# Experts' outputs computed by token instead of by feature, and first scores moved within the embedding

## The diff under test

`outputs` now takes gelu's results as the stationary operand (128 hidden features x 128 tokens, f32) and the second weights (64 columns) as the moving one, so results stand by token, one expert in one PSUM bank, two banks in turn. VectorE multiplies them with the gate's weight, broadcast along the features (`weigh`), and GpSimd adds each expert's term to the tokens themselves (`add_term`). The spreading matmuls, their copies and the folds are gone; the second biases come from one f16 matmul per tile of tokens (`bias_sum`), the high and low parts of the weights and biases being laid side by side on partitions (`B2A` with four small DMA moves). The last expert is weighed and added in two halves. In the embedding, the third batch's first step comes before the second batch's projections, the first tile of scores now stands with the class scores at the third batch's step 5 instead of 4, and the copies of the first queries and keys move from VectorE to GpSimd. The wait for the first half of the first batch's parts becomes a semaphore of its own.

```diff
+        eterm = later(own + 2 * AD + 2 * AE, TERM_RING * TILES * D).rearrange("p (r t d) -> p r t d", r=TERM_RING, d=D)
...
-            def copy_spread(b, p):
-                act.wait_ge(spread_done, b * PAIRS + p + 1)
-                if not (b == 0 and p < 2):
-                    act.wait_ge(term_ready, 2 * (b * PAIRS + p - 1))
-                nc.scalar.activation(wspread[:, p % 2, :], banks(6, 2), ACT.Copy).then_inc(spread_copied, 1)
...
-            def first_queries_again():
-                dve.wait_ge(q_hi, 2)
-                nc.vector.tensor_copy(QA[0:64, 0:SEQ], QB[0:64, 0:SEQ]).then_inc(hi_first, 1)
-            def first_keys_again():
-                dve.wait_ge(k_hi, 2)
-                nc.vector.tensor_copy(KA[0:64, 0:SEQ], KB[64:128, 0:SEQ]).then_inc(hi_first, 1)
...
-            first_queries_again()
             centre_first(1)
-            first_keys_again()
-            project_low(1, slice(0, SEQ), SEQ)
+            project_queries_low(1, slice(0, SEQ), SEQ)
             sum_squares(1)
+            project_keys_low(1, slice(0, SEQ), SEQ)
+            scale_first(1)
+            first_maxima(0)
+            split_low(1)
             values_low(0)
             first_class_scores()
-            first_maxima(0)
-            scale_first(1)
-            split_low(1)
             for i in range(1, 4):
                 first_maxima(i)
...
+            def add_bias(b):
+                dve.wait_ge(bias_done, b + 1)
+                dve.wait_ge(term_added, b * E + 1)
+                tokens = tokens_of_tiles(b, 0, TILES)
+                nc.vector.tensor_tensor(tokens, ps[:, 6, :].rearrange("p (t d) -> p t d", d=D), tokens, ALU.add).then_inc(bias_added, 1)
...
-            def term(b, p):
-                dve.wait_ge(spread_copied, b * PAIRS + p + 1)
-                dve.wait_ge(pair_done, b * PAIRS + p + 1)
...
-                for k in range(2):
-                    part = slice(512 * k, 512 * k + 512)
-                    nc.vector.tensor_tensor((eterm if p else esum)[:, part], ps[:, 4 + k, :], wspread[:, p % 2, part], ALU.mult).then_inc(term_ready, 1)
+            def term(b, e):
+                k = b * E + e
+                dve.wait_ge(expert_done, k + 1)
+                if k >= TERM_RING:
+                    dve.wait_ge(term_added, k - TERM_RING + 1)
+                weigh(b, e, 0, TILES, ps[:, 4 + e % 2, :])
+            def weigh(b, e, first, count, outputs):
+                w = weights[:, b * TILES + first:b * TILES + first + count, e].unsqueeze(2).broadcast_to([128, count, D])
+                nc.vector.tensor_tensor(eterm[:, e % TERM_RING, first:first + count, :], outputs.rearrange("p (t d) -> p t d", d=D), w,
+                                        ALU.mult).then_inc(term_ready, 1)
...
+                    if u == 2:
+                        add_bias(b)
+                    if u == 6 and b == B - 1:
+                        class_token()
+                    if u:
+                        term(b, u - 1)
+                    elif b:
+                        term(b - 1, E - 1)
                     beside(b, u)
-                    if u == 1 and 0 < b < B - 1:
-                        split_sum(b - 1)
-            def split_last():
-                p = PAIRS - 2
-                dve.wait_ge(sum_ready, (B - 1) * (PAIRS - 1) + p - 1)
-                dve.wait_ge(term_ready, 2 * ((B - 1) * PAIRS + p + 1))
-                nc.vector.tensor_tensor(esum, esum, eterm, ALU.add).then_inc(last_added, 1)
...
-            split_last()
...
-            dve.wait_ge(spread_copied, B * PAIRS)
-            for k in range(2):
-                part = slice(512 * k, 512 * k + 512)
...
-                    dve.wait_ge(last_first, 1)
-                else:
-                    dve.wait_ge(pair_done, B * PAIRS)
-                nc.vector.tensor_tensor(eterm[:, part], ps[:, 4 + k, :], wspread[:, p % 2, part], ALU.mult).then_inc(term_ready, 1)
             class_token_sum()
             for k in range(2):
-                tokens = h_tok[:, (B - 1) * TILES + 4 * k:(B - 1) * TILES + 4 * k + 4, :]
-                dve.wait_ge(fold_done, B + k)
-                nc.vector.tensor_tensor(tokens, ps[:, 6 + k, 256 * k:256 * k + 256].rearrange("p (t d) -> p t d", d=D), tokens,
-                                        ALU.add).then_inc(tokens_done, 1)
+                if k == 0:
+                    dve.wait_ge(last_half, 1)
+                    dve.wait_ge(term_added, B * E - TERM_RING)
+                else:
+                    dve.wait_ge(expert_done, B * E)
+                weigh(B - 1, E - 1, 4 * k, 4, ps[:, 5 - k, 256 * k:256 * k + 256])
+                if k == 0:
+                    dve.wait_ge(term_added, B * E - 1)
+                dve.wait_ge(term_ready, B * E + k)
+                tokens = tokens_of_tiles(B - 1, 4 * k, 4)
+                nc.vector.tensor_tensor(tokens, tokens, eterm[:, (E - 1) % TERM_RING, 4 * k:4 * k + 4, :], ALU.add).then_inc(tokens_done, 1)
...
+            pool.wait_ge(q_hi, 2)
+            nc.gpsimd.tensor_copy(QA[0:64, 0:SEQ], QB[0:64, 0:SEQ]).then_inc(hi_first, 1)
+            pool.wait_ge(k_hi, 2)
+            pool.wait_ge(hi_first, 1)
+            nc.gpsimd.tensor_copy(KA[0:64, 0:SEQ], KB[64:128, 0:SEQ]).then_inc(hi_first, 1)
...
-            def add_term(b, p):
-                pool.wait_ge(term_ready, 2 * (b * PAIRS + p + 1))
-                nc.gpsimd.tensor_tensor(esum, esum, eterm, ALU.add).then_inc(sum_ready, 1)
+            def add_term(b, e):
+                k = b * E + e
+                pool.wait_ge(term_ready, k + 1)
+                if e == 1:
+                    pool.wait_ge(bias_added, b + 1)
+                elif e:
+                    pool.wait_ge(term_added, k)
+                tokens = h_tok[:, b * TILES:(b + 1) * TILES, :]
+                nc.gpsimd.tensor_tensor(tokens, tokens, eterm[:, e % TERM_RING, :, :], ALU.add).then_inc(term_added, 1)
+            def add_terms(b, first, last):
+                for e in range(first, last):
+                    add_term(b, e)
+            add_terms(0, 0, 2)
             rstd(N2 + 2, 128, TILES)
-            add_term(0, 1)
+            add_terms(0, 2, 5)
             gate_power(1)
-            add_term(0, 2)
-            for b in range(1, B):
-                add_term(b - 1, PAIRS - 1)
+            add_terms(0, 5, E)
+            for b in range(1, B - 1):
+                add_terms(b, 0, 3)
                 gate_power(b + 1)
                 if b == 1:
                     rstd(N2 + 3, 128, TILES + 1)
-                for p in range(1, PAIRS - 1 if b < B - 1 else PAIRS - 2):
-                    add_term(b, p)
+                add_terms(b, 3, E)
+            gate_power(B)
+            add_terms(B - 1, 0, E - 1)
...
+            def embed_steps(b, first, last, at={}):
+                pe.wait_ge(x_landed[b], 32)
+                for i in range(first, last):
+                    if i == 4:
+                        pe.wait_ge(*((padded, 2 * b + 2) if b < 2 else (padded_late, 2 * b - 2)))
+                    for work in at.get(i, ()):
+                        work()
+                    ins = embed_step(b, i, *((NP // 2, NP // 2) if b == 0 else ()))
+                if last == 8:
+                    ins.then_inc(emb_done, 1)
...
-            embed(1, {1: [lambda: sum_halves(0)], 7: [lambda: transposed(1, TILES, 128)]})
+            embed(1, {1: [lambda: sum_halves(0)]})
+            transposed(1, TILES, 128)
+            embed_steps(2, 0, 1)
             project_queries_keys(1, SEQ)
             sum_halves(1)
             project_values(1, TILES, 128)
-            embed(2, {4: [first_class_scores, tile(0)], 5: [tile(1)], 6: [tile(2)], 7: [lambda: transposed(2, TILES, 128)]})
+            embed_steps(2, 1, 8, {5: [tile(0), first_class_scores], 6: [tile(1)], 7: [tile(2), lambda: transposed(2, TILES, 128)]})
             first_scores_of_tile(3)
             pe.wait_ge(first_free, 4)
             project_queries_keys(2, SEQ)
             pe.wait_ge(first_free, 5)
             sum_halves(2)
             project_values(2, TILES, 128)
-            embed(3, {3: [tile(4)], 4: [tile(5)], 5: [tile(6)], 6: [tile(7)], 7: [lambda: transposed(3, TILES, 128)]})
+            embed(3, {2: [tile(4)], 4: [tile(5)], 5: [tile(6)], 6: [tile(7)], 7: [lambda: transposed(3, TILES, 128)]})
...
-            def outputs(b, u):
-                pe.wait_ge(gelu_done, b * HT + 2 * u + 2)
-                if b == u == 0:
+            def outputs(b, e):
+                k = b * E + e
+                last_expert = k == B * E - 1
+                pe.wait_ge(gelu_done, b * HT + 2 * e + 2)
+                if k == 0:
                     pe.wait_ge(acc_free, B + 1)
-                for k in range(2):
-                    if u % 2 == 0 and not b == u == 0:
-                        pe.wait_ge(term_ready, 2 * (b * PAIRS + u // 2 - 1) + k + 1)
+                elif k >= 2:
+                    pe.wait_ge(term_ready, k - 1)
+                for i in range(TILES):
```

(167 more changed lines are left out.)

75 lines of the change are left out of this document (12 added, 63 removed).

## The computation

```python
def _L0_ffn_ref(x, Wg, bg, W1, b1, W2, b2):          # B=4, L=1025, D=64, H=256, E=8, all f32
    xf = x.reshape(-1, D)
    gate_logits = xf @ Wg + bg
    top_w, top_i = jax.lax.top_k(gate_logits, TOP_K)      # TOP_K = 2
    top_w = jax.nn.softmax(top_w, axis=-1)
    w_dense = jnp.sum(jax.nn.one_hot(top_i, E, dtype=xf.dtype) * top_w[..., None], axis=1)
    out = jnp.zeros_like(xf)
    for e in range(E):
        h = jax.nn.gelu(xf @ W1[e] + b1[e], approximate=False)
        out = out + w_dense[:, e:e + 1] * (h @ W2[e] + b2[e])
    return out.reshape(B, L, D)
h = _L0_tok_ref(x, L0_tok_W)
h = jnp.concatenate([cls_tok broadcast to the batches, h], axis=1)
h = h + _L0_attn_ref(_layernorm(h), Wq, bq, Wk, bk, Wv, bv, beta)
h = h + _L0_ffn_ref(_layernorm(h), Wg, bg, W1, b1, W2, b2)
```

## Baseline

| quantity | value |
|---|---|
| median of 3 executions | 286.49 us (286.02 to 288.01) |
| the profiled execution, its own time | 286.21 us |
| its span | 284.4 us |
| TensorE matmul busy | 257.3 us (90%) |
| TensorE weight loads | 121.6 us (43%) |
| VectorE / ScalarE / GpSimd busy | 188.2 / 184.6 / 121.3 us |
| granted TensorE clock | 0.999 of full speed |
| share of TensorE in the chain that ended last | 58%, its largest line the outputs' (L1878) with 13% |

### Profiler output for the unedited kernel

One profiled execution on the slowest core, in us unless ns is written; L12 is line 12 of the kernel. 1 busy time (PEld: TensorE's weight loads), 2 busy tenths in 40 slices (PEclk: granted clock), 3 DMA queues, 4 the chain that ended last, 5 costly groups with the idle time before them and its releaser, 6 DMA issues.

```text
span 284.4 us, 6171 instructions
## 1 busy us (share of the span) xinstructions
PE 257.3 (90%) x2525; PEld 121.6 (43%) x2525; DVE 188.2 (66%) x366; ACT 184.6 (65%) x218; POOL 121.3 (43%) x90
## 2 busy tenths in 40 slices
PE   0788799999999998998989999899999999999995
PEld 0753343336555564664756333234223323224244
DVE  3156287667888877679789668867772566193156
ACT  0223444649869769679986786866677577774730
POOL 1011812497895883994902223530632123340300
PEclk9999999999999999999999999999999999999999
DMA  6999993504000400000000000001000010001001
GB/s 159 272 325 348 286 193 61 116 2 112 2 3 0 113 2 2 2 1 2 2 2 2 2 1 0 0 2 38 0 2 0 2 37 0 2 1 39 0 2 37
DMA packets 19271, 15.48 MB, mean 54 GB/s; under 512 B 8076, under 2 KB 17678, under 8 KB 19244
## 3 DMA queue, kind: packets, MB, share of 16 engines
q1 hardware_dynamic: 14596, 10.64, 16.2%
q10 hardware_dynamic: 4648, 4.46, 5.7%
HBM read 11.68 MB, written 1.05 MB: 45 GB/s over the span
## 4 chain that ended last, share of the span: by engine, by line
PE 58%; DVE 18%; ACT 9%; DMA 5%; issue 5%; SPq 2%; POOL 1%; DVEq 0%; ACTq 0%; POOLq 0%
PE ps L1878 13%; PE ps L1646 7%; PE ps L1858 7%; DMA xs<-x_dram 5%; PE ps L1448 4%; PE ps L1665 4%; PE ps L1860 4%; PE ps L1617 3%; DVE xs L1213 3%; ACT xs L664 2%; ACT xs L677 2%; PE ps L1672 2%; DVE mpart L990 2%; PE ps L1566 2%; DVE chosen L1067 1%
## 5 line engine op out<-in xcount | busy, mean ns | idle before, releaser
L1388 POOL TENSOR_TENSOR xs<-xs 128x1024 f16<-128x1024 f32 x24 | 51.2, 2150 | 17.1 <-ACT xs L677 15.6
L733 ACT ACTIVATE xs<-ps,b_sb 128x1024 f32<-128x1024 f32 x32 | 33.9, 1110 | 15.3 <-PE ps L1861 15.3
L1418 POOL TENSOR_TENSOR xs<-xs 128x1024 f32<-128x1024 f32 x10 | 23.7, 2370 | 42.8 <-DVE xs L1213 42.8
L1213 DVE TENSOR_TENSOR xs<-ps,xs 128x512 f32<-128x512 f32 x30 | 19.3, 685 | 29.2 <-PE ps L1878 20.4
L664 ACT ACTIVATE xs<-ps 128x1024 f16<-128x1024 f32 x32 | 33.3, 1041 | 6.4 <-PE ps L1646 6.0
L990 DVE TENSOR_REDUCE mpart<-ps 128x1 f32<-128x512 f32 x48 | 31.4, 689 | 6.4 <-PE ps L1617 6.4
L1858 PE MATMUL ps<-FA,WA 128*128 128x512 f16 x128 | 33.3, 381 | 1.7 <-ACT xs L677 1.3
L677 ACT ACTIVATE xs<-ps 128x1024 f32<-128x1024 f32 x32 | 33.4, 1043 | 1.9 <-POOL xs L1388 1.9
L1448 PE MATMUL ps<-xs,G 128*64 128x512 f32 (+1 forms) x160 | 31.4, 518 | 2.4 <-DMA xs<-x_dram 2.4
L1878 PE MATMUL ps<-xs,w_sb 128*64 128x512 f32 x128 | 30.8, 603 | 0.6 <-DVE xs L1213 0.6
L733 ACT ACTIVATE QA<-ps,b_sb 128x1024 f32<-128x1024 f32 x16 | 16.9, 1109 | 11.3 <-PE ps L1861 11.3
(11 more groups left out here) (240 smaller groups left out, 522.8 us busy)
## 6 DMA issues: line engine op xcount, KB each, us to landing
xs<-x_dram ACTq DMA_DIRECT2D x3, 1024.0 KB, 17.8
xs<-x_dram SPq DMA_DIRECT2D x3, 1024.0 KB, 19.0
w1f<-w_dram SPq DMA_DIRECT2D x2, 512.0 KB, 15.4
QB<-xs SPq DMA_DIRECT2D x6, 128.0 KB, 2.4
KB<-xs SPq DMA_DIRECT2D x6, 128.0 KB, 2.3
out_dram<-h_tok SPq DMA_DIRECT2D x3, 256.0 KB
wf_sb<-wf_dram SPq DMA_DIRECT2D x1, 630.0 KB
xs<-x_dram SPq DMA_DIRECT2D x1, 576.0 KB, 9.4
```

Of the source, the lines that this page charges most:

```text
L733: nc.scalar.activation(hid(x), banks(2 * (x % 2), 2), ACT.Gelu, bias=b1_sb[:, n:n + 1], scale=1.0 / WSCALE).then_inc(gelu_done, 1)
L1213: nc.vector.tensor_tensor((eterm if p else esum)[:, part], ps[:, 4 + k, :], wspread[:, p % 2, part], ALU.mult).then_inc(term_ready, 1)
L1388: nc.gpsimd.tensor_tensor(Plo[:, t % PART_RING, :], P32[:, t % P_RING, :], Phi[:, t % PART_RING, :], ALU.subtract).then_inc(plo_done, 1)
```

## Measured

The kernel now needs 14.9% more time.

The changed kernel takes 328.87 us (median of 4, 327.5 to 330.46) against 286.25 us before: ratio 1.1487, 95% interval 1.1452 to 1.1522. It is 42.6 us slower. The profiled execution's span is 325.5 us against 284.4, so 41.1 us more, at a granted clock of 1.00.

What follows compares the result with a forecast made beforehand. The prediction took TensorE to bound the kernel in both the embedding and the experts. It summed 286.5 + 56 for the experts' outputs - 13 of savings = 329.5 us, and predicted 329 us, range 318 to 336.

Steps and rivals of the forecast that it cites:

- the forecast's +56: Experts' second product in f32: 32 records, 3.6 us per expert instead of 1.87, 1.75 us more for each of 32 experts.
- The spreads of the gate's weights: 16 spreads of weights, 0.4 us each, no longer needed: -6.5 us.
- The folds: Shorter folds of the experts' results: about -2 us.
- The tail: After the last outputs, split, fold and waits shrink to one multiplication and one addition of about 0.4 us each: -2.5 us.
- TensorE's waits in the experts: Idle waits of TensorE that the experts' longer steps hide: -2 us.
- The embedding: From 20 to 60 us TensorE idles only about 3.8 us, so moving first scores and copies changes little: 1.5 us either way.
- VectorE and GpSimd: In the experts, about the same work by expert as by pair; neither gets near a step of 5 us.
- The strongest way to the other side: Experts' outputs: loads hide, 64 columns set the pace, only savings stay: 276 us; faster by over 1% given 0.05.

## Review

### Why the prediction was right

**Main cause: the f32 weight tiles.** With gelu's results as the stationary operand, an expert's outputs need 16 f32 matmuls of the source, 32 records, and each loads 128 f32 weight columns. The distance from record to record is 0.113 us, so an expert's outputs take 3.62 us where 8 records of 512 streamed columns took 1.87 us. Over 32 experts that is 56.0 us, on an engine that was busy 126.6 of the experts' 130.3 us and had nowhere to hide it. The array streams no more than before (32 times 64 columns for an expert against 8 times 512). When only 64 weight columns were loaded, with the outputs of half the tokens left out, the same 32 records came 0.060 us apart and the kernel took 284.6 us (one execution) in place of 328.9. When twice as many columns streamed through unchanged 128-column tiles, it took 330.9 us, nearly the same. The loads set the pace, then, and not the streamed columns, what is written to PSUM or a cost of each record. With gelu's results and the second weights in f16, where records with a 128-column load came 0.03 us apart, the same order by token took 268.1 us.

The Trainium skill, "TensorE: Matmul & The Clock Gate", section "LDWEIGHTS (loading the stationary operand)", gives columns / 1.2 ns for a load. For 128 columns that makes 107 ns, an estimate by that page; the traces' 0.113 us from record to record agree within 6 ns. By its section "Weight-path perf modes", the fast load asks for 128 weight columns and a type other than FP32; the 0.03 us of the f16 records and the 0.113 us of the f32 ones agree.

**Point by point.** The prediction took the price of the new form from a place where it already stood, the fold at the end of the kernel before: 16 records with the same 128x128 f32 tile and 64 streamed columns in 1.98 us, 0.113 us each. The changed kernel has the same 0.113 us, and 32 times (3.62 - 1.87) us are the forecast's +56. It then took off 13 us:

- The spreads of the gate's weights, 16 of about 0.4 us on TensorE: forecast -6.5, their busy time in the trace before is 6.1 us and all of it is gone.
- The folds: forecast -2. Three folds of 32 f16 records ran 0.94 us each; four groups of 8 took their place. The difference of about 1.9 us is an estimate from the 0.03 us between such records and was not isolated.
- The tail: forecast -2.5. From the end of the last outputs to the end of the span, 6.1 us became 3.3, so -2.8.
- TensorE's waits in the experts: forecast -2; they fell from 3.7 to 0.4 us, so -3.3.
- The embedding: forecast nothing, with 1.5 us either way. This was the mis-sized term, the only one outside what was allowed for it. Alone it gave 2.2 us (284.1 against 286.3), and the first expert's product starts 2.4 us earlier after the change. What TensorE could gain was read as a ceiling of 3.8 us of idle time, but which waits would end was not asked: 2.5 us of waits were for VectorE's split of the normalised tokens, and with this part alone 0.6 us of them were left.
- VectorE and GpSimd: forecast about the same work. In the experts VectorE fell from 82.1 to 75.1 us and GpSimd rose from 36.9 to 52.6 us; against 176.6 us of experts that cost nothing, as forecast.

These sum to 56.0 - 6.1 - 1.9 - 2.8 - 3.3 - 2.2 = +39.7 us against 41.1 us between the spans; the remaining 1.4 us are not assigned. The mechanism and its price were right, but that the forecast of +43 met the measured +42.6 so closely is in part luck: the savings were forecast 3.3 us too small (waits and embedding above all), the unassigned 1.4 us worked the other way, and so did 1.5 us by which the medians lie further apart than the two profiled executions (the profiled one of the changed kernel, 327.5 us, is the fastest of its four).

The strongest way to the other side was that the loads would hide behind 64 streamed columns, as with the four-column weights of the class token's outputs, and the kernel would end at 276 us. It failed at f32's load of 128 columns. With that load gone its sign is right: with gelu's results and the second weights in f16, a lower precision, the changed kernel (by token) took 268.1 us and the kernel before (by feature) 274.5 us, 6.5 us more. In the two profiled executions 4.9 us of that lie behind the last outputs, where the folds are gone, and 1.0 us in the experts; the embedding's 2.2 us, measured in f32 alone, do not show between these two, whose experts begin within 0.2 us of each other. The new order was not what cost time; its f32 weight tiles were.

What was wrong was in the experiments' expectations: that 64-column tiles would give back the whole 56 us (it gave 44.3: an expert's outputs took 2.01 us and not 1.85, and TensorE idled 6.4 us in the experts in place of 0.4, most of it for the gate's chain on VectorE), and that in f16 by token a step would be 2.5 us and the kernel 225 to 240 us. It took 265.7 us, and the step is 3.14 us in either order, since two gelus of 1.06 us each and a first product whose end ScalarE waits 1.02 us for take turns on the same banks.

### What to carry to other kernels

Before swapping which operand is stationary, count the weight loads and their type, and the columns that stream for each: load and stream overlapped here, and the longer one was the price. An f32 tile of 128 columns cost about 0.113 us whether 64 or 128 columns streamed, so when 512 streamed columns per load became 64, the product nearly doubled in time (1.87 to 3.62 us). In f16 the same swap did the experts no harm (113.5 against 114.4 us), and the tail without folds was most of the gain (5.9 against 10.8 us). If the new form already stands anywhere in the trace, take the distance from start to start there, times the count of records (an f32 matmul is two).

### What the hardware showed

- Weight loads of 128 f32 columns hide a stream of about equal length through the same full array: with 64 streamed columns the distance was 0.113 us, with 128 it was (3.84 - 0.275) / 31 = 0.115 us, and 32 loads took 3.65 us in both. That 128 streamed f32 columns alone take as long is an estimate: the class token's outputs, with four-column weights, stream 64 in (1.95 - 0.219) / 31 = 0.056 us, so 128 in about 0.11. By the same row the 0.060 us of the 64-column tiles may be the stream's and not the load's.
- Both f16 kernels lost clock where TensorE paused, which the f32 kernels before and after did not in the experts (1.00 in both). Windows of the timed f16 kernel by token (columns as above; granted clock third from the end):

```profile
162.00:164.00 2.00, 1.14 (x6) 0.23 (x6) 1.97 (x4) 0.30 (x1) 0.00 (x0) 1.00 0.00 0
164.00:166.00 2.00, 0.00 (x0) 0.00 (x0) 0.56 (x2) 2.00 (x3) 1.26 (x1) 0.81 0.01 4
166.00:168.00 2.00, 1.54 (x22) 1.54 (x22) 1.59 (x3) 0.81 (x2) 0.92 (x1) 0.50 0.00 0
168.00:170.00 2.00, 2.00 (x13) 0.61 (x11) 0.98 (x2) 0.55 (x1) 1.92 (x3) 0.50 0.00 0
170.00:172.00 2.00, 2.00 (x22) 1.13 (x22) 1.74 (x1) 1.36 (x2) 1.47 (x2) 0.50 0.00 0
172.00:174.00 2.00, 1.74 (x13) 0.35 (x11) 1.74 (x4) 0.97 (x2) 0.11 (x1) 0.99 0.00 0
```

After a stretch of 1.14 us busy and one of none, the grant fell from 2.4 GHz to the 1.2 GHz level until 172 us; an expert's 16 output records at 167.29 us took 1.06 us there, against 0.64 us at full clock. The kernel by feature in f16 was granted 0.50 from 186 to 188 us and again in its tail, after TensorE had idled 2.57 us, and its last fold took 3.65 us in place of 1.98. A kernel that frees its bounding engine can hand part of the gain back in this way.
